# Moving the copy of the turned samples from ScalarE to VectorE, and unrolling the gather loop on GpSimd, in a fused attention and deformable-convolution kernel

**Trace summary.** One profiled execution on the slowest core, in us unless ns is written; L12 is line 12 of the kernel. 1 busy time (PEld: TensorE's weight loads), 2 busy tenths in 40 slices (PEclk: granted clock), 3 DMA queues, 4 the chain that ended last, 5 costly groups with the idle time before them and its releaser, 6 DMA issues.

```text
span 13301.2 us, 500856 instructions
## 1 busy us (share of the span) xinstructions
PE 10546.8 (79%) x187900; PEld 7928.0 (60%) x187900; DVE 7815.1 (59%) x11589; ACT 8997.5 (68%) x19604; POOL 6776.2 (51%) x6194
## 2 busy tenths in 40 slices
PE   3678888888888888888888888888888888841888
PEld 2346666666666666666666666666666666631667
DVE  6556666565665666566556656665665666531644
ACT  1357777777777777777777777777777777741778
POOL 0024554545455554545455454545545454566467
PEclk8779999999999999999999999999999999975999
DMA  4234454444544454444445444444445444431454
GB/s 131 56 86 120 118 122 118 122 114 120 124 115 121 119 120 115 120 122 117 120 120 121 115 119 122 116 118 123 120 117 119 116 118 122 119 69 27 115 131 122
DMA packets 1846511, 1512.53 MB, mean 114 GB/s; under 512 B 1006689, under 2 KB 1381985, under 8 KB 1841569
## 3 DMA queue, kind: packets, MB, share of 16 engines
q1 hardware_dynamic: 1834468, 1474.31, 45.0%
q0 software_dynamic: 9216, 2.38, 0.2%
HBM read 1297.68 MB, written 178.25 MB: 111 GB/s over the span
## 4 chain that ended last, share of the span: by engine, by line
PE 40%; issue 17%; ACT 9%; DVE 8%; DVEq 8%; POOLq 7%; POOL 4%; SPq 3%; DMA 2%; ACTq 1%
PE bank_small L994 9%; PE windows L1036 8%; PE bank_small L1047 5%; POOLq L692 4%; PE bank_scores L913 4%; PE windows L1010 3%; PE bank_post L967 3%; DVE bank_post L1536 3%; DVEq L1485 3%; DVEq L1535 2%; POOLq L694 2%; DVEq L1521 2%; POOL gbuf L768 2%; DVE prod L1592 2%; ACT hats L1245 2%
## 5 line engine op out<-in xcount | busy, mean ns | idle before, releaser
L1592 DVE TENSOR_TENSOR prod<-windows,wy 128x640 f32<-128x640 f32 x4032 | 3303.9, 821 | 3149.3 <-PE windows L1010 2267.7
L691 POOL TENSOR_TENSOR prod<-prod 128x768 f32<-128x768 f32 x1344 | 2460.0, 1830 | 4664.0 <-DVE prod L1592 4660.6
L1036 PEld LDWEIGHTS windows<-fx,hats 64*64 64x64 f32 x129024 | 2611.0, 136 | 1565.8 <-issue 1480.7
L1036 PE MATMUL windows<-fx,hats 64*64 64x80 f32 x129024 | 3253.4, 240 | 347.3 <-ACT valt L1292 154.1
L1245 ACT ACTIVATE hats<-hats,cst 128x512 f32<-128x512 f32 x4032 | 2886.7, 716 | 104.4 <-DMA hats<-sample_columns 65.6
L1249 ACT ACTIVATE hats<-hats 128x512 f32<-128x512 f32 x4032 | 2523.0, 626 | 0.5
L1536 DVE SCALAR_TENSOR_TENSOR bank_post<-xpad,lepw,bank_post 128x448 f32<-128x448 f32 x2688 | 1851.8, 689 | 222.3 <-issue 1.3
L994 PE MATMUL bank_small<-wom,ofp 128*128 128x216 f32 x8064 | 1620.5, 357 | 0.0
L696 POOL TENSOR_TENSOR val<-prod 128x384 f32<-128x384 f32 x1344 | 1448.1, 1077 | 268.5 <-issue 229.8
L693 POOL TENSOR_TENSOR prod<-prod 128x384 f32<-128x384 f32 x1344 | 1469.5, 1093 | 197.2 <-issue 7.3
L994 PEld LDWEIGHTS bank_small<-wom,ofp 128*128 128x128 f32 x8064 | 1498.4, 197 | 30.8 <-issue 1.5
(11 more groups left out here) (196 smaller groups left out, 12915.8 us busy)
## 6 DMA issues: line engine op xcount, KB each, us to landing
hats<-sample_columns SPq DMA_DIRECT2D x2688, 336.0 KB
ksel<-k_windows SPq DMA_DIRECT2D x3136, 32.0 KB
vsel<-v_windows SPq DMA_DIRECT2D x3136, 32.0 KB
fx<-map_columns SPq DMA_DIRECT2D x64, 420.0 KB
xpad<-in_x SPq DMA_DIRECT2D x17, 1568.0 KB, 11.2
q_windows<-qb SPq DMA_DIRECT2D x112, 224.0 KB, 2.5
k_windows<-kb SPq DMA_DIRECT2D x112, 224.0 KB, 3.1
v_windows<-vb SPq DMA_DIRECT2D x112, 224.0 KB, 3.2
```

The costliest lines, as they stand in the source:

```text
L691: pool.tensor_tensor(v[:, :, 0:n], v[:, :, 0:n], v[:, :, n:2 * n], ALU.add)
L1036: last[h] = pe.matmul(o[m], hat[:, m], fx[XP * h:XP * h + XP, g, row:row + WR, :].rearrange("p r c -> p (r c)"), start=True, stop=True)
L1592: dve.tensor_tensor(o, x, w.unsqueeze(3).to_broadcast([128, 2, CP * WR, CG]), ALU.mult).then_inc(s_wm, 1)
```

**Starting point.**

- median of 3 runs: 13279.47 us (13275.05 to 13303.12)
- the profiled execution, its own time: 13303.12 us
- its span in the trace: 13301.2 us
- granted TensorE clock, mean: 0.92
- TensorE matmul busy: 10546.8 us (79%)
- VectorE busy: 7815.1 us (59%)
- ScalarE busy: 8997.5 us (68%)
- GpSimd busy: 6776.2 us (51%)

**Computes.**

```python
# layer 0, per image
x = x + dwconv3x3(x); q, kv = qkv(layernorm(x))          # 49 windows of 8x8 pixels
idx = top4(mean_q @ mean_k.T)                            # windows to attend to
o = attention(q, k[idx], v[idx]) + dwconv5x5(v)          # "lepe"
xh = xh + o @ wo; xh = xh + mlp(layernorm(xh))
# layer 1, per image
offset_feat = relu(w_off @ concat(relu(w_fsm @ gated_x), 2 * feat_up))
dy, dx, mask = conv3x3(offset_feat)                      # 8 groups x 9 taps = 72 samples a pixel
val = bilinear(feat_up, py + dy, px + dx) * sigmoid(mask)
out = relu(einsum('bgckhw,ogck->bohw', val, w_dcn) + b_dcn) + x
```

**Modification.** Three things move. `copy_samples`, 2240 copies in the span, is issued by VectorE with `tensor_copy`, right behind `weigh` of the same slot, and no longer by ScalarE with an ACTIVATE behind the layer 0 work of the slot; ScalarE's wait for `weigh` in those slots goes with it, and the drain at the end is split to match. The general path's loop of 9 rounds is unrolled: indices and weights are read in place, and the sum goes straight to `val`. The three small buffers of that loop go.

```diff
--- before.py
+++ after.py
@@ -255,10 +255,6 @@
         gix = sb("gix", [128, S, 2, 2], U32)
         gw = sb("gw", [128, S, 2, 2])
         gbuf = sb("gbuf", [128, 8, 2, 2, CG])
-
-        gin = sb("gin", [128, 8, 2, 2], U32)
-        gwn = sb("gwn", [128, 8, 2, 2])
-        gsum = sb("gsum", [128, 8, CG])
 
         s_w = sem("weights_loaded")
         s_src = sem("small_maps_loaded")
@@ -756,32 +752,25 @@
                     pool.drain()
                     pool.tensor_tensor(gw[:, :, 1], gw[:, :, 1], lx, ALU.mult)
                     pool.drain()
-                    with pool.Fori(0, S // 8) as n:
-                        pool.tensor_copy(gin[:].rearrange("p s x y -> p (s x y)"),
-                                         gix[:].rearrange("p s x y -> p (s x y)")[:, bass.ds(n * 32, 32)])
-                        pool.tensor_copy(gwn[:].rearrange("p s x y -> p (s x y)"),
-                                         gw[:].rearrange("p s x y -> p (s x y)")[:, bass.ds(n * 32, 32)])
-                        pool.drain()
+                    for n in range(S // 8):
                         for s in range(8):
                             for x in range(2):
                                 for y in range(2):
                                     pool.indirect_dma_start(
                                         gbuf[:, s, x, y], None, fmap,
-                                        bass.IndirectOffsetOnAxis(ap=gin[:, s, x, y:y + 1], axis=0)
+                                        bass.IndirectOffsetOnAxis(ap=gix[:, 8 * n + s, x, y:y + 1], axis=0)
                                     ).then_inc(s_fb, 16)
                         pool.wait_ge(s_fb, 32 * 16)
                         hold(pool, "pool")
                         pool.inc_swdge_sem([s_fb], [32 * 16], mode="sub")
                         g = gbuf[:].rearrange("p s x y c -> p (s x y) c")
-                        pool.tensor_tensor(g, g, gwn[:].rearrange("p s x y -> p (s x y)").unsqueeze(2)
+                        pool.tensor_tensor(g, g, gw[:, 8 * n:8 * n + 8].rearrange("p s x y -> p (s x y)").unsqueeze(2)
                                            .to_broadcast([128, 32, CG]), ALU.mult)
                         pool.drain()
                         pool.tensor_tensor(gbuf[:, :, 0], gbuf[:, :, 0], gbuf[:, :, 1], ALU.add)
                         pool.drain()
-                        pool.tensor_tensor(gsum[:], gbuf[:, :, 0, 0], gbuf[:, :, 0, 1], ALU.add)
-                        pool.drain()
-                        pool.tensor_copy(val[t % 2][:, bass.ds(n * (8 * CG), 8 * CG)],
-                                         gsum[:].rearrange("p s c -> p (s c)"))
+                        pool.tensor_tensor(val[t % 2][:, 8 * n * CG:8 * (n + 1) * CG].rearrange("p (s c) -> p s c", c=CG),
+                                           gbuf[:, :, 0, 0], gbuf[:, :, 0, 1], ALU.add)
                         pool.drain()
                 pool.drain().then_inc(s_vok, 1)
 
@@ -1284,14 +1273,6 @@
                 act.wait_ge(s_rab, cnt(i, NT, t + 1))
                 act.activation(v, v, ACT.Relu, scale=-1.0, bias=1.0).then_inc(s_wh, 1)
 
-            def copy_samples(i, t, p, bank):
-
-                act.wait_ge(s_vt, cnt(i, NP * NT, NP * t + p + 1))
-                wait(act, s_do, cnt(i, NT, t - 1))
-                k = min(2, KK - 2 * p)
-                act.activation(valt[t % 2][:, 2 * p:2 * p + k, :], bank[:, 0:k, SPARE:SPARE + 128],
-                               ACT.Copy).then_inc(s_ve, 1)
-
             def relu(i, t):
                 act.wait_ge(s_do, cnt(i, NT, t + 1))
                 wait(act, s_fin, cnt(i, NT, t - 1))
@@ -1343,11 +1324,6 @@
                             outside_sum(fi, ft)
                         if xi is not None:
                             x_slot(xi, t * Q + q)
-                        bi, bt, p = pair_of(di, t, q) if di is not None else (None, None, None)
-                        if bi is not None:
-
-                            act.wait_ge(s_wm, cnt(di, NT * Q, t * Q + q + 1))
-                            copy_samples(bi, bt, p, hb[(t * Q + q) % 2])
                         if fi is not None and q in (PXT + 1, PXT + 2):
                             masks(fi, ft, q - PXT)
                         if hi is not None:
@@ -1359,10 +1335,8 @@
             with act.Fori(2, NIMG) as i:
                 body((i, 0), (i, -1))
             body(None, NIMG - 1)
-            for t, p in LAST_PAIRS:
-                copy_samples(NIMG - 1, t, p, hb[p % 2])
-                if p == NP - 1:
-                    relu(NIMG - 1, t)
+            for t in range(NT - 2, NT):
+                relu(NIMG - 1, t)
 
         @block.vector
         def _(dve):
@@ -1580,6 +1554,13 @@
                 dve.wait_ge(s_fm, cnt(i, NT, t + 1))
                 dve.tensor_scalar(flag[0:1, t % 4:t % 4 + 1], bm[0:1, 472:473], 0.0, None, ALU.is_gt).then_inc(s_fl, 1)
 
+            def copy_samples(i, t, p, bank):
+
+                dve.wait_ge(s_vt, cnt(i, NP * NT, NP * t + p + 1))
+                wait(dve, s_do, cnt(i, NT, t - 1))
+                k = min(2, KK - 2 * p)
+                dve.tensor_copy(valt[t % 2][:, 2 * p:2 * p + k, :], bank[:, 0:k, SPARE:SPARE + 128]).then_inc(s_ve, 1)
+
             def weigh(i, t, q):
                 if q % CPG == 0:
                     wait(dve, s_val, cnt(i, NG * NT, NG * t + q // CPG - 1))
@@ -1622,6 +1603,8 @@
                             if bi is not None:
                                 dve.wait_ge(s_vt, cnt(bi, NP * NT, NP * bt + p + 1))
                             weigh(di, t, q)
+                            if bi is not None:
+                                copy_samples(bi, bt, p, hb[n % 2])
                         if xi is not None:
                             w = step_of(n, 5)
                             if w is not None:
@@ -1639,6 +1622,8 @@
             with dve.Fori(2, NIMG) as i:
                 body((i, 0), (i, -1))
             body(None, NIMG - 1)
+            for t, p in LAST_PAIRS:
+                copy_samples(NIMG - 1, t, p, hb[p % 2])
 
 
 def kernel(**inputs):
```

**Effect.** Slower: a run takes 1.4% more time than it did.

The change made the kernel slower by 1.4%: 13465.69 us (13452.15 to 13472.7) against 13277.26 us (13258.2 to 13303.12), ratio 1.0139, 95% interval 1.012 to 1.0158. That is 188 us. The mean granted TensorE clock was 0.916 to 0.918 in the runs after and 0.92 in the profiled execution before.

What follows compares the result with a forecast made beforehand. The bounding engine changes by slot: VectorE in layer 1 stretches with depthwise taps, TensorE in others. 390 - 154 - 40 - 10, about +190 us, gave 13470 us, slower by 1.4%, range 13290 to 13690 us.

Steps and rivals of the forecast that it cites:

- the copies on VectorE: Layer 1 slots with depthwise taps, VectorE full: copies at 0.40 us, 896 us in total, lengthen 0.44 of them, about 390 us.
- TensorE's waits: Layer 1 slots: TensorE's 154.1 us of waiting for the copy mostly go, since the copy follows the multiply at once.
- relief for ScalarE: Post stages: ScalarE, rid of the copies, is available earlier, which gives perhaps 40 us more.
- the gather loop: General path on GpSimd: unrolling drops three small copies in each of nine rounds, saving about 10 us once.
- What comes back: Savings against the copies' cost: TensorE's waits for the copy, 154.1 us, and ScalarE's earlier availability, perhaps 40 us.
- The delay of the maxima: Two of three attention windows: copy stands ahead of VectorE's maxima, for which ScalarE already waited 625.7 us; no separate size.
- The way to the other side: Outside VectorE-bound slots: ScalarE's freed 808 us outweigh the copies' cost within them, ending near 13130 us; chance of faster 0.19.

**Why the prediction was right in its time and wrong in its terms.**

The forecast of 13470 us met the measured 13465.69 us, the direction and the size of the loss. Its sum was 390 us for the copies on VectorE, less 154 us of TensorE's waits and 40 us of relief for ScalarE, less 10 us for the gather loop: +186 us. The runs give 148 - 32 + 60 = +176. Every term was off, and the errors cancelled: that the total met is luck.

**Main cause.** Of the 188 us, the copies moved to VectorE make 115 us and the unrolled gather loop 60 us, each measured alone; 13 us are left over. The forecast had the first cause and not the second.

**The copies, foreseen: VectorE's time in the slots with depthwise taps.** With the copies alone moved to VectorE the kernel took 115 us more. With VectorE copying only in the slots without taps it took 32 us less than before, so the 147 us between the two come from the copies in the slots with taps. In the slots with 5x5 taps this is VectorE's time: over 14 images they took 103 us more with the copies on VectorE, and no more without any copy. The slots with 3x3 taps took 77 us more with the copies on VectorE, but 82 us more with no copy at all, so their part is not shown to be VectorE's.

**The size of that term, 390 us forecast, 148 us measured.** The step took 0.40 us for a copy and called VectorE full in all 111 slots of 252 with taps, with drains filling most of what was not busy. First, the copy's record is 0.387 us on the mean, but VectorE's busy time rose by only 654 us for 2240 copies (7815.1 to 8469.6), 0.29 us each, as records of neighbours overlap: one multiply began at 6085.69 and lasted 0.82 us, and the copy behind it began at 6086.42. The Trainium skill, Perfetto Trace Analysis, section DVE / Act Engine Instruction, has the profiler show an instruction of VectorE from its execution to the acknowledgement of its writes; the overlap in this trace agrees with that. Second, VectorE was not full: in the slots with 5x5 taps and a copy it was idle for 0.61 of 3.2 us before, and 0.41 us of that were waits for other engines, mostly TensorE, and not drains; in a third of these slots the waits were over 0.5 us. With the copies alone moved, its idle time there fell to 0.45 us, and the slots grew by 0.13 us each, not by 0.40. The 148 us come from the kernel with no copy, whose clock was lower; at an equal clock the price would be at most about 210 us (an estimate, 0.0045 of 13240 us more), still far from 390.

**What comes back, 194 us forecast, 32 us measured.** The step took TensorE's waits for the copy, 154.1 us, as time that would be saved, and added 40 us for ScalarE's relief. With the copy left out altogether the kernel took only 32 us less: ScalarE's busy time fell by 532 us, not by the 808 us of the copies' records, and its wait for VectorE's maxima grew from 625.7 to 1025.0 us. A wait listed for one engine was no saving here, and ScalarE, busy 18 of 25 us, was not what limited most slots. The granted clock was lower in those runs, 0.915 to 0.917 against 0.920 to 0.923; all of that on the path would hide some 80 us (an estimate, 0.006 of 13240 us), which still leaves what comes back under the 194 us.

**The gather loop, -10 us forecast, +60 us measured: the wrong sign.** The step counted the three small copies that go from each round, and they did: from the branch to the drain, the one tile that runs the code took 417 us in place of 430. It did not ask what the unrolled code costs in the 447 tiles that do not run it. There the branch now steps over 288 gathers instead of 32, and the time from the branch to the instruction behind it went from 0.4 to 2.8 us at the median. GpSimd's wait there went from 121 to 1388 us, with 520 more packets on the instruction queue. With the loop alone unrolled the kernel took 60 us more, 42 of them by the traces in the last image, where a tile takes 17 to 19 us and GpSimd was busy 82% of the time before. In the other images most of the stall is hidden: GpSimd's wait for VectorE's products fell from 4660.6 to 3638.9 us. Unrolled by three, the kernel took 23 us more. That the length of the skipped code costs the time is shown by these three kernels; that it is code being fetched is inferred from the packets. The Trainium skill, Runtime: NRT & Kernel Launch, Instruction fetch mechanics, says that a taken branch to a target outside the pages held makes the engine wait for a fetch of it, and the growing packet count agrees.

**The delay of the maxima.** The forecast held it inside the rest. ScalarE's wait for VectorE's maxima of the attention scores did double, from 625.7 to 1267.0 us, but most of the rise came with no copy on either engine too (1025.0 us), where nothing stands ahead of the maxima. With the copy on VectorE behind the maxima the loss was 84 us, and 115 us with it ahead of them, with intervals that overlap, so up to some 30 us may be due to the place; that stays open.

**The clock, in no term of the forecast.** The changed kernel ran at a mean granted clock of 0.916 to 0.918, and TensorE was busy 10597.7 us in place of 10546.8; with either part of the change alone the clock was 0.919 to 0.922. Whether this makes the 13 us that the two parts leave over is not shown.

**The way to the other side**, ScalarE's relief being worth more than the copies cost, would have ended near 13130 us. It fails for all copies, as 32 us came back with the copies gone altogether against 148 us that they cost on VectorE. With VectorE copying only in the slots without taps the kernel did end 32 us below the kernel before, though not near 13130 us.

**What to carry to other kernels.**

Here a copy moved to another engine cost nothing that shows where that engine had time and much where it had little, so look at it slot by slot: with VectorE copying only outside its full slots the kernel took 13229.94 us against 13261.89, with all copies there 13377.35. Price a branch by the tiles that skip it: unrolling a path taken once cost 60 us in all to make that one pass 13 us shorter. And when a forecast of a two-part change is met, measure the parts before trusting it, as three wrong terms summed to the right time here.

**What the runs showed of the hardware that was not expected.**

A branch over code on GpSimd was cheap or dear by the length that it skips: over the tiles that skip the code, 0.4 us at the median with 32 gathers behind it, 2.8 us with 288, and with 96 either about 0.4 us or over 1 us (237 of 447 tiles). The instruction queue moved 1278, 1798 and 1580 packets in the kernels with 32, 288 and 96. The record of the branch itself does not show this: it lasted 45 and 50 ns. And the record of the copy on VectorE exceeds what it adds to the engine's busy time: 0.387 us on the mean against 0.29 us.
